# Graph attention layer: the run maxima are turned back into a bank and subtracted by VectorE

**Trace summary.** The page is one execution under the profiler, slowest core; times in us unless marked ns, Lnnn a source line. Parts: engine busy times, 40 slices in busy tenths (PEclk is TensorE's granted clock), DMA queues, the critical chain, the costliest instruction groups (busy, mean ns, idle before and its releaser), DMA issues.

```text
span 3037.1 us, 33944 instructions
## 1 busy us (share of the span) xinstructions
PE 2478.2 (82%) x8628; PEld 1225.3 (40%) x8629; DVE 1963.0 (65%) x4535; ACT 647.8 (21%) x1119; POOL 1203.1 (40%) x1152
## 2 busy tenths in 40 slices
PE   0000299999999999999999999999809888787798
PEld 0000155555555555555555555555402222222243
DVE  3432376676676666666666666666479999787800
ACT  2211022222222222222222222222200111111212
POOL 4737266566566566566566556322100000000000
PEclk9999999999999999999999999999959999899987
DMA  3335511111111111111111111000020000000000
GB/s 123 135 115 186 193 28 27 22 28 28 23 28 29 24 29 30 25 29 31 25 31 33 25 31 27 26 23 21 14 90 4 1 1 0 0 0 0 0 1 3
DMA packets 179496, 113.12 MB, mean 37 GB/s; under 512 B 145584, under 2 KB 158609, under 8 KB 178274
## 3 DMA queue, kind: packets, MB, share of 16 engines
q0 software_dynamic: 45856, 48.11, 6.8%
q1 hardware_dynamic: 128750, 31.43, 4.6%
q10 hardware_dynamic: 4832, 33.00, 2.7%
HBM read 64.75 MB, written 71.55 MB: 45 GB/s over the span
## 4 chain that ended last, share of the span: by engine, by line
PE 77%; DMA 8%; DVE 7%; issue 4%; POOL 2%; ACT 1%; ACTq 0%; SPq 0%; POOLq 0%; DVEq 0%
PE bank L713 24%; PE quad L819 13%; PE bank L737 12%; PE bank L735 12%; PE quad L701 6%; PE quad L857 3%; PE bank L692 2%; PE quad L815 1%; DMA wf<-in_L_gnn_b_msg 1%; PE quad L820 1%; PE bank L723 1%; DMA ends_owner_d<-ends_pair 1%; DMA edge_rows<-rows_f 1%; DMA srow<-dst_rows,found_i 1%; DVE hot_key L1378 1%
## 5 line engine op out<-in xcount | busy, mean ns | idle before, releaser
L536 POOL DMA_INDIRECT h_stage<-in_x,src_ring x784 | 815.5, 1040 | 238.9 <-issue 238.3
L713 PE MATMUL bank<-em,run_hot 128*128 128x512 f32 x1776 | 816.7, 592 | 1.3 <-ACT spb L963 0.9
L1242 DVE TENSOR_TENSOR em<-quad,blk_f 128x1024 f32<-128x1024 f32 x444 | 531.1, 1217 | 407.0 <-PE quad L701 405.3
L952 ACT ACTIVATE em<-bank 128x512 f32<-128x512 f32 x444 | 264.9, 597 | 1132.9 <-PE bank L737 1132.8
L819 PE MATMUL quad<-hot_key,hot_lo 128*128 128x500 bf16 x1260 | 460.0, 397 | 31.0 <-DVE hot_key L1378 0.8
L713 PEld LDWEIGHTS bank<-em,run_hot 128*128 128x128 f32 x1776 | 336.1, 189 | 308.7 <-issue 269.8
L735 PE MATMUL bank<-em,identf 128*128 128x512 f32 x888 | 456.2, 595 | 4.2 <-ACT em L952 3.5
L737 PE MATMUL bank<-minus_f,run_max 128*128 128x256 f32 x1776 | 457.8, 380 | 0.0
L737 PEld LDWEIGHTS bank<-minus_f,run_max 128*128 128x128 f32 x1776 | 338.5, 191 | 237.6 <-issue 214.2
L1378 DVE TENSOR_SCALAR hot_key<-iota_key,key_s 128x500 bf16<-128x500 f16 x1260 | 426.8, 339 | 0.0
L1250 DVE TENSOR_TENSOR em<-em 128x1024 f32<-128x1024 f32 x222 | 271.0, 1221 | 164.2 <-ACT em L952 164.2
(11 more groups left out here) (272 smaller groups left out, 1458.4 us busy)
## 6 DMA issues: line engine op xcount, KB each, us to landing
edge_rows<-rows_f ACTq DMA_DIRECT2D x8, 3222.7 KB
h_stage<-in_x,src_ring POOLq DMA_INDIRECT x784, 2.3
fence<-fence_d SPq DMA_DIRECT2D x1, 7680.0 KB, 35.6
node_sums<-pads SPq DMA_DIRECT2D x1, 6400.0 KB, 44.3
acc<-node_sums SPq DMA_DIRECT2D x5, 1280.0 KB, 12.1
ef_in<-in_edge_attr ACTq DMA_DIRECT2D x8, 781.2 KB
edge_rows<-h_stage SPq DMA_DIRECT2D x97, 64.0 KB, 3.2
ends_sums_d<-spb SPq DMA_DIRECT2D x222, 2.0 KB
```

The source lines that it names most:

```text
L536: pool.indirect_dma_start(h_stage[:, k, j, :], None, x, bass.IndirectOffsetOnAxis(ap=src_ring[:, c % 2, n % HCH, j:j + 1], axis=0)).then_i ...
L713: mm = pe.matmul(bank[5][:, :], run_hot[:, b, :], em[:, b, j, :, :, :].rearrange("p i a o -> p (i a o)"), start=(j == 0), stop=(j == G - 1))
L952: act.activation(scores(b, 2 * q, 2), bank[7 - q % 2][:, :].rearrange("p (k o) -> p k o", o=F), ACT.Exp).then_inc(exp_done, 1)
L1242: dve.tensor_tensor(em[:, b, 2 * q:2 * q + 2, :, :, :].rearrange("p j i a o -> p j i (a o)"), quad[:, 2 * q % 4:2 * q % 4 + 2, :].rearrang ...
```

**Old kernel.**

| what | us |
|---|---|
| median of three runs | 3040.04 |
| the profiled execution | 3038.93 |
| its span | 3037.1 |
| TensorE busy in the span | 2478.2 (82%) |
| VectorE busy | 1963.0 (65%) |
| ScalarE busy | 647.8 (21%) |
| GpSimd busy | 1203.1 (40%) |
| chain that ended last: TensorE, its share | 77% |

**Task.**

```python
def _L0_gnn_ref(feat, efeat, W_msg, b_msg, W_attn, b_attn, src, dst):
    w_m = (efeat @ W_msg + b_msg).reshape(E, in_f, -1)      # E x 16 x 16
    w_a = (efeat @ W_attn + b_attn).reshape(E, in_f, -1)
    h_src = feat[src][:, :, None]
    e1 = w_m * h_src
    e2 = w_a * h_src
    seg_max = jax.ops.segment_max(e2, dst, num_segments=N)
    ex = jnp.exp(e2 - seg_max[dst])
    denom = jax.ops.segment_sum(ex, dst, num_segments=N)
    attn = ex / denom[dst]
    ft = jax.ops.segment_sum(e1 * attn, dst, num_segments=N)
    return ft.sum(axis=1)

def reference(...):
    x = _layernorm(x + _L0_gnn_ref(x, edge_attr_16, ..., src, dst))
    return _layernorm(x + _L1_gnn_ref(x, stack([src, dst]), ...))   # two GIN layers, log_softmax
```

**Modification.** TensorE turns the run maxima of a step back (`turn_back`, two 128x128 transposes into bank 7), and VectorE subtracts them from the scores in place, four slots in one instruction. ScalarE's exponentials work in place on `em`, two a step in place of four. The orders of the engines change with it: `weigh` is split around the scans, the totals of a step all come two steps later. Beside that the fences are loaded in two parts, and the tables in memory that take the sums are zeroed from a tile of their own at the loop's start, waited for in step 3 and 4.

```diff
-            sp.dma_start(fence[:, :, :].rearrange("p a s -> p (a s)"),
-                         fence_d.rearrange("(b a) s -> b (a s)", b=1).to_broadcast([P, 2 * S])).then_inc(fence_in, 16)
+            for s0, s1 in ((0, 4 * P), (4 * P, S)):
+                sp.dma_start(fence[:, :, s0:s1], fence_d[:, s0:s1].unsqueeze(0).to_broadcast([P, 2, s1 - s0])).then_inc(fence_in, 16)
...
-            sp.dma_start(node_sums.rearrange("(t p) c -> p t c", p=P), pads[:, 0:2 * C].unsqueeze(1).to_broadcast([P, NT, 2 * C])).then_inc(zeros_set, 16)
...
+            sp.wait_ge(zeros_ready, 1)
...
+            sp.dma_start(node_sums.rearrange("(t p) c -> p t c", p=P), zeros[:, :].unsqueeze(1).to_broadcast([P, NT, 2 * C])).then_inc(zeros_set, 16)
...
# TensorE
-            def subtract(t, b, q):
...
-                to = bank[7 - q % 2]
-                pe.matmul(to[:, :].rearrange("p (k o) -> p k o", o=F), identf[:, :], scores(b, 2 * q, 2), start=True, stop=False)
+            def turn_back(t, b):
+
+                pe.wait_ge(run_scanned, 4 * t + 4)
+                ge(pe, shifted, 2 * t)
                 for h in range(2):
-                    mm = pe.matmul(to[:, :].rearrange("p (j h c) -> p j h c", j=2, h=2)[:, :, h, :], run_max[:, b, h, :],
-                                   minus_f[:, :].unsqueeze(1).to_broadcast([P, 2, P]), start=False, stop=(h == 1))
-                mm.then_inc(runs_subtracted, 1)
+                    mm = pe.transpose(bank[7][:, h * P:(h + 1) * P], run_max[:, b, h, :], identf[:, :])
+                mm.then_inc(runs_back, 1)
...
-                subtracts(0, 1)
+                totals(0)
                 for j in (4, 5):
                     message(t, b, j)
-                totals(4, 5)
+                totals(1, 2)
                 for j in (6, 7):
                     message(t, b, j)
-                subtracts(2)
+                totals(3, 4, 5)
+                turn_max(t, b)
                 totals(6, 7)
-                subtracts(3)
                 if left >= 2:
                     turn(t + 2, (b + 2) % 3)
                 if left >= 1:
-                    for j in (0, 1):
+                    for j in range(4):
                         message(t + 1, (b + 1) % 3, j)
-                turn_max(t, b)
...
+                turn_back(t, b)
# ScalarE
-                    act.activation(scores(b, 2 * q, 2), bank[7 - q % 2][:, :].rearrange("p (k o) -> p k o", o=F), ACT.Exp).then_inc(exp_done, 1)
+            def exps(t, b):
+                for q in range(2):
+                    act.wait_ge(shifted, 2 * t + q + 1)
+                    act.activation(scores(b, 4 * q, 4), scores(b, 4 * q, 4), ACT.Exp).then_inc(exp_done, 1)
# VectorE
-                if before >= 1:
-                    for q in range(2):
-                        weigh(t - 1, (b + 2) % 3, q)
                 raise_empty(t + 1, (b + 1) % 3, i if b < 2 else i + 1)
...
+                if before >= 1:
+                    weigh(t - 1, (b + 2) % 3, 0)
...
+                if before >= 1:
+                    weigh(t - 1, (b + 2) % 3, 1)
+                dve.wait_ge(runs_back, t + 1)
+                for q in range(2):
+                    slots = em[:, b, 4 * q:4 * q + 4, :, 0, :]
+                    dve.tensor_tensor(slots, slots, bank[7][:, 0:C].rearrange("p (i o) -> p i o", i=F).unsqueeze(1)
+                                      .to_broadcast([P, 4, F, F]), ALU.subtract).then_inc(shifted, 1)
```

More of the change, by code:

```diff
@@ L115, in program @@
         counts = sb("counts", [1, 3], I32)
-        minus_f = sb("minus_f", [P, P], F32)
         ends_no = sb("ends_no", [P, ENDS], F32)
@@ L215, in program @@
         nodec = sb("nodec", [P, 3], I32, level1)
+        zeros = sb("zeros", [P, 2 * C], F32, level1)
         level1.close()
@@ L291, in program @@
         (
-            runs_ready, runs_turned, ends_ready, ends_out_d, ends_in, ends_rows, ends_rows_out, ends_rows_in, zeros_set, run_hot_ready, run_scanned,
-            row_copied, ends_clear, scan_done, runs_subtracted, ends_kept, ends_sums_in, ends_less, ends_factor, ends_turned, ends_scaled, ends_added, ends_evicted, ends_set
+            runs_ready, runs_turned, ends_ready, ends_out_d, ends_in, ends_rows, ends_rows_out, ends_rows_in, zeros_ready, zeros_set, run_hot_ready, run_scanned,
+            row_copied, ends_clear, scan_done, runs_back, shifted, ends_kept, ends_sums_in, ends_less, ends_factor, ends_turned, ends_scaled, ends_added, ends_evicted, ends_set
         ) = [sem(n) for n in (
-            "runs_ready runs_turned ends_ready ends_out_d ends_in ends_rows ends_rows_out ends_rows_in zeros_set run_hot_ready run_scanned "
-            "row_copied ends_clear scan_done runs_subtracted ends_kept ends_sums_in ends_less ends_factor ends_turned ends_scaled ends_added ends_evicted ends_set").split()]
+            "runs_ready runs_turned ends_ready ends_out_d ends_in ends_rows ends_rows_out ends_rows_in zeros_ready zeros_set run_hot_ready run_scanned "
+            "row_copied ends_clear scan_done runs_back shifted ends_kept ends_sums_in ends_less ends_factor ends_turned ends_scaled ends_added ends_evicted ends_set").split()]
         node_in = [sem(f"node_in{i}") for i in range(5)]
@@ L405, in _ @@
             sp.wait_ge(fence_out, 16)
-            sp.dma_start(fence[:, :, :].rearrange("p a s -> p (a s)"),
-                         fence_d.rearrange("(b a) s -> b (a s)", b=1).to_broadcast([P, 2 * S])).then_inc(fence_in, 16)
+            for s0, s1 in ((0, 4 * P), (4 * P, S)):
+                sp.dma_start(fence[:, :, s0:s1], fence_d[:, s0:s1].unsqueeze(0).to_broadcast([P, 2, s1 - s0])).then_inc(fence_in, 16)
             sp.wait_ge(ends_out_d, 16)
             sp.dma_start(ends_own[:, :], ends_owner_d.rearrange("(a p) -> a p", a=1).to_broadcast([P, ENDS])).then_inc(ends_in, 16)
-            sp.dma_start(ends_sums_d.rearrange("t a c -> t (a c)")[:, 0:C * 2], pads[0:T, 0:2 * C]).then_inc(zeros_set, 16)
-            sp.dma_start(ends_sums_d.rearrange("t a c -> t (a c)")[:, C * 2:C * 4], pads[0:T, 0:2 * C]).then_inc(zeros_set, 16)
-            sp.dma_start(node_sums.rearrange("(t p) c -> p t c", p=P), pads[:, 0:2 * C].unsqueeze(1).to_broadcast([P, NT, 2 * C])).then_inc(zeros_set, 16)
             for n in range(5, 6):
@@ L429, in _ @@
                 keep_h(n)
+            sp.wait_ge(zeros_ready, 1)
+            for k in range(2):
+                sp.dma_start(ends_sums_d[:, k, :], zeros[0:T, :]).then_inc(zeros_set, 16)
+            sp.dma_start(node_sums.rearrange("(t p) c -> p t c", p=P), zeros[:, :].unsqueeze(1).to_broadcast([P, NT, 2 * C])).then_inc(zeros_set, 16)
             sp.dma_start(x_sb[:, 0:NT - 1, :], x[0:(NT - 1) * P, :].rearrange("(t p) f -> p t f", p=P)).then_inc(in_x, 16)
             sp.dma_start(x_sb[0:N - (NT - 1) * P, NT - 1, :], x[(NT - 1) * P:N, :]).then_inc(in_x, 16)
-            sp.wait_ge(zeros_set, 48)
             for t in range(HSTEPS):
@@ L435, in _ @@
                     keep_h(n)
+                if t == 3:
+                    sp.wait_ge(zeros_set, 48)
                 if t >= 3:
@@ L520, in _ @@
             link(pool.memset(x_sb[:, :, :], 0.0))
-            for m, one in ((identf, 1.0), (identb, 1.0), (minus_f, -1.0)):
+            for m, one in ((identf, 1.0), (identb, 1.0)):
                 link(pool.memset(m[:, :], 0.0))
@@ L617, in _ @@
             pool.memset(ends_max[:, :, :, :], -BIG).then_inc(ends_clear, 1)
+            pool.memset(zeros[:, :], 0.0).then_inc(zeros_ready, 1)
             pool.sem_inc(row_copied, HSTEPS)
-            pool.wait_ge(zeros_set, 48)
             for t in range(HSTEPS):
@@ L623, in _ @@
                     collect(n)
+                if t == 4:
+                    pool.wait_ge(zeros_set, 48)
                 if t >= 4:
@@ L720, in turn_max @@
                 pe.wait_ge(max_taken, 4 * t + 4)
-                ge(pe, exp_done, PAIRS * t)
+                ge(pe, run_scanned, 4 * t)
                 for h in range(2):
@@ L746, in totals @@
                             total(t - 2, (b + 1) % 3, j)
-                def subtracts(*pairs):
-                    for q in pairs:
-                        if before >= 1:
-                            subtract(t - 1, (b + 2) % 3, q)
-                subtracts(0, 1)
+                totals(0)
                 for j in (4, 5):
                     message(t, b, j)
-                totals(4, 5)
+                totals(1, 2)
                 for j in (6, 7):
                     message(t, b, j)
-                subtracts(2)
+                totals(3, 4, 5)
+                turn_max(t, b)
                 totals(6, 7)
-                subtracts(3)
                 if left >= 2:
@@ L786, in _ @@
                 step(3 * n3 - 3 + b, b, 3, 2 - b)
[L787 to L792, removed]
+            for b in (1, 2):
+                for j in range(G):
+                    total(3 * n3 - 3 + b, b, j)
             pe.wait_ge(ends_factor, 1)
@@ L947, in keep_turned @@
```

(27 more changed lines are left out.)

**After the run.** Change in run time: -3.9%.

The changed kernel took 2922.39 us (median of four, 2913.97 to 2930.01) against 3042.14 us before (median of four), a ratio of 0.9607 with a 95% interval of 0.9577 to 0.9638. It is faster, by 120 us, where 296 us had been forecast.

A forecast was written before the change was run, and what follows sets the result against it. TensorE set the pace at 16.27 us a step; VectorE's 13.39 us plus stalls would make about 13.6 us. Over 111 steps that saves 296 us: 3040 - 296 = 2744 us, 8 in 10 between 2690 and 2840.

The forecast's parts named there:

- TensorE stops being the limit, and VectorE needs 13.39 us a step: Edge loop: TensorE falls from 16.27 to 9.70 us a step; VectorE needs 11.06 + 2.33 = 13.39 us.
- The round trip of scan, turn and subtraction is covered by the second weighting: Edge loop: the second weighting, about one score long, only just covers the new round trip if TensorE is free in time.
- 0.1 to 0.4 us of stalls a step: Edge loop: stalls of 0.1 to 0.4 us bring a step to about 13.6 us.
- 6.88 us of subtractions less 0.31 us of turns: TensorE's edge-loop step: four subtractions, together 6.88 us, go; one added pair of turns costs 0.31 us.
- TensorE at 1.2 GHz throughout and 3390 us: Strongest way to slower: gaps keep TensorE at 1.2 GHz, 19.4 us a step, about 3390 us; slower had chance 0.04.
- The split fence and the moved zeroing count as zero: Both lie beside the chain and were counted as no change in time.
- GpSimd stays just hidden: Edge loop: GpSimd needs 13.77 us in gathering steps, 89 of 96, but fetches a step early, so should stay hidden.

**Why the prediction was right in its mechanism and wrong in its size.**

The forecast was 2744 us, between 2690 and 2840; 2922 us was measured. The direction was right and the gain was 120 us in place of 296.

**TensorE stops being the limit, and VectorE needs 13.39 us a step: right.** Where VectorE never waits, a step of the changed kernel took 13.24 us. The two new subtractions took 2.34 us together, against 2.33 us forecast from the scores.

**The round trip of scan, turn and subtraction is covered by the second weighting: right.** In the whole run of the changed kernel the subtraction waited 1.6 us for TensorE's turn.

**"0.1 to 0.4 us of stalls a step": this term failed.** The forecast gave no row for it. VectorE stood 203.6 us before scores and waited for TensorE's messages, 7.7 us of it before the first score of the loop; the 195.9 us left, for messages 6 and 7, are 1.76 us a step. Against 0.25 us, the middle of the forecast, that is 1.51 us too little in each of 111 steps, 168 us of the 178 us by which the time was missed.

**The main cause is TensorE's clock.** Freed of 6.57 us of work a step (6.88 us of subtractions less 0.31 us of turns), TensorE finished its first total and then idled 2.77 us, until VectorE had done the new subtractions and emptied the first banks. In most steps the four instructions of its totals 1 and 2, close behind this gap, took 3.5 or 3.6 us, while the same four took 1.88 us when the gap was filled; the granted clock was 0.83 to 0.86 in the stretches from 500 to 2000 us, where it had been 1.00. The slow totals stood ahead of the messages that VectorE needed next. Of the two levels, 2.4 and 1.2 GHz, the lower was in force just where TensorE was needed. Three runs show it:

- With seven products of no use put into the gap, about 3 us more work a step, and nothing else changed, the clock was 1.00 and the kernel took 2759.4 us.
- With two totals moved into the gap, so that the idle time came in pieces of 1.07, 0.53 and 1.54 us, the clock was 0.99, most steps took 13.18 us and the kernel 2746.4 us: 176 us less, with the same work.
- With the messages moved ahead of the totals and the gap kept, the clock stayed at 0.85, VectorE's wait moved to the scans and the subtraction, and the kernel took 2899.2 us.

The Trainium skill, in "TensorE: Matmul & The Clock Gate", section "HAM oscillation — how this bites in real kernels", describes a matmul kernel in which each burst of matmuls is followed by a wait of some 3 to 5 us for a DMA, and the next burst starts at half rate, every time. This case's trace agrees in kind, with four instructions at 3.53 us behind the gap and six of the same shape at 2.74 us a little later. It differs in size: the gap here is 2.77 us and a wait for VectorE, and behind 14 of 109 such gaps in the loop the four took 1.88 us.

**The clock was seen, but as the wrong kind of risk.** The prediction named it only as a way to the other side, TensorE at 1.2 GHz throughout and 3390 us. By the forecast's own 19.4 us a step TensorE would then have had no gaps left, and in the kernel before, where it had none, the clock was 1.00. What happened lies between: in most steps the clock falls at the gap, in it or within 1 us behind it, comes back in the burst that follows, and costs VectorE 1.7 or 2.4 us on the way. The time that TensorE's fixed order gives to the gap was never laid out: after the turn and one total the order lets it do nothing until VectorE has subtracted twice and scored once.

**The split fence and the moved zeroing count as zero: about right, and not tried alone.** The first score of the loop started 4.9 us later, and the way from the last step to the reading of the node sums was 7.9 us shorter; what of this they did is not shown.

**GpSimd stays just hidden: this failed in ten late steps.** The forecast gave GpSimd 13.77 us a step and left out that in these steps its fetch waits some 4 us more for the store of a block just gathered. They took 17.4 us on average in the changed kernel, against 14.94 and 15.79 us around them. With two totals moved, VectorE lost 46.3 us in eleven such waits. The kernel before had the same chain, with fetches at 1784.46 and 1800.98 us, 16.5 us apart; there a step of TensorE was as long and hid it.

**That the kernel with two totals moved met the forecast of 2744 us is in part luck.** Its average step is 13.63 us, where 13.6 us had been forecast, but it comes from 98 steps of 13.2 us, less than forecast, and eleven late ones of 17.6 us on average, which it did not have.

**What to carry to other kernels.**

Taking work from the engine that sets the pace opens gaps in it; when that engine is TensorE, lay out its fixed order step by step, find the longest gap and what stands behind it, and price those instructions at the lower clock too. Check the granted clock of the stretch, beside the busy time, as soon as TensorE is not busy all the time. A gap is best filled by moving work that is ready into it: here one such move was worth 176 us, more than the 120 us of the change itself, where products of no use were worth 163 us.

**What the runs showed that was not expected.**

Adding about 3 us of useless products to each step of TensorE made the kernel 163 us faster than the changed one. The clock fell with a repeated idle time of 2.77 us (0.83 in the stretch from 900 to 1200 us) and hardly did with pieces of 1.07, 0.53 and 1.54 us (0.99), though TensorE was idle for no less of the stretch: 67 of 300 us against 61. The waits of most steps took only two values, 1.69 and 2.44 us, and the steps 14.94 and 15.79 us in turn. The longer wait belongs to steps in which messages 4 and 5 behind the gap ran at the lower level too; why the two kinds alternate, and why 15 steps with the same order show no wait, stays open.
